# Two feature products and a small network: tile 1 in two transfers, layer 1 of all blocks behind the last product

## The chip, the cores and the metric

The kernel runs on one core of a Trainium2 chip. The metric is the device time of one execution in microseconds (us). Before the change the median of three runs is 118.86 us (118.08, 118.86 and 119.22).

## The reference

Two feature matrices, white and black, each 512 x 5120, are multiplied with the same weight matrix and clipped to 0..1. A small network of 32, 32 and 1 outputs follows.

```python
wh = jnp.clip(white_features @ W_ft.T, 0.0, 1.0)      # W_ft: 256 x 5120
bh = jnp.clip(black_features @ W_ft.T, 0.0, 1.0)
x = jnp.concatenate([wh, bh], axis=1)                 # 512 x 512
x = jax.nn.relu(x @ W1.T + b1)                        # W1: 32 x 512
x = jax.nn.relu(x @ W2.T + b2)                        # W2: 32 x 32
return (x @ W3.T + b3) * side_to_move[:, None]        # W3: 1 x 32
```

Everything is float32.

## The kernel before

**Tiles.** The 5120 inputs are cut into 40 tiles of 128. A tile is 128 partitions by 1280 columns: 256 weight columns, 512 white columns (one for each position of the batch) and 512 black ones. Its transfer carries 640 KB. Eight slots hold the raw tiles (`raw`), so tile 8 goes into the slot of tile 0, tile 9 into that of tile 1, and so on. SyncE (SP) issues all these transfers on one queue, in the order of the tiles (lines 219 to 232). Tile 0 comes in two transfers (512 columns, then 768), with a semaphore for each; every other tile comes in one. The list `ARRIVALS` (line 60) names the tiles that come in several transfers and their columns, and `COMES_IN` (line 61) tells for each piece of work which of the transfers it waits for. From tile 8 on, an issue waits until the slot's old tile has been split.

**Split.** TensorE works on rounded values, so each tile is split in two: ScalarE (ACT) copies `raw` into `high` with rounding (line 266), and VectorE (DVE) computes `low` = `raw` - `high` (line 311). A product is then made of three: high by high, high by low, low by high. Tiles 0 to 3 are split in pieces, weights, white and black by themselves; the weights of these four are rounded on VectorE (line 356). Tiles 4 to 7 are split whole.

**Products.** TensorE (PE) accumulates four blocks, two halves of the 256 outputs by two sides, in four banks `acc`. Tiles 0 to 3 are multiplied in pieces (`tile_in_pieces`, products on line 438): first white high by high and low by high, then the same for black, then the products with the low features. From tile 8 on the tiles go in pairs, whose kinds stand in the string `PAIRS`. A pair of kind C is split with one VectorE instruction over both tiles (line 384) and multiplied plainly, 12 products of 512 columns to a tile. Pairs of kind S use a scheme with seven products in place of eight; for these VectorE also makes sums of the tiles (lines 328 to 348) and splits them (line 374), and the products go by lines 482 to 484 into further banks `p`. In one pair of kind D a part of the split is done by a transfer that adds. Pair 4 (tiles 8 and 9) is S, pairs 5 and 6 (tiles 10 to 13) are C, pair 11 (tiles 22 and 23) is C again.

**The end.** The last pair (tiles 38 and 39) is multiplied block by block (`grouped`, line 536): blocks 0, 1 and 2 one after the other, and block 3 in two halves of 256 columns. After each, VectorE adds what the seven-product pairs left (`finish`, line 407) and clips (line 410). Layer 1 (`layer1`, line 546) multiplies a clipped block with its part of W1, in four quarters of the batch, each waiting for its quarter to be clipped. Four products of the program stand as eight rows in the trace, since a float32 product is recorded as two. Layer 1 of block 0 stands between blocks 2 and 3, layer 1 of block 1 between the two halves of block 3, layer 1 of blocks 2 and 3 behind these. Then come bias, layer 2 (line 571), layer 3 (line 576) and the store.

Order on each engine is the order written in the program; engines meet at semaphores only.

Of the kernel before, what the change touches and what calls it, by code (L numbers as in the profile page):

```python
# [16 lines left out]
BATCH = 512  # L17
IN = 5120
H = 256
# [4 lines left out]
ROW = H + SIDES * BATCH  # L24
# [4 lines left out]
GROUPS = SIDES * HB  # L29
# [18 lines left out]
BLACK = slice(H + BATCH, ROW)  # L48
# [8 lines left out]
PIECES = [[W_COLS, slice(H, H + BATCH // 2), slice(H + BATCH // 2, H + BATCH), BLACK]] \  # L57
    + [[W_COLS, WHITE, BLACK]] * (FINE - 1) + [[WHOLE]] * (RING - FINE)

ARRIVALS = [[slice(0, H + BATCH // 2), slice(H + BATCH // 2, ROW)]]  # L60
COMES_IN = [[0, 0, 1, 1]]

PARAMS_AFTER = 2 * RING
EXTRA = sum(len(p) for p in PIECES) - RING
# [42 lines left out]
def feature_net_kernel(  # L107
# [22 lines left out]
    with ctx:  # L130
# [6 lines left out]
        def sem(name):  # L137
            return ctx.enter_context(nc.semaphore(name))
# [34 lines left out]
        last_halves = ((HALVES[0], p7), (HALVES[1], p6))  # L173

        piece_loaded = [[sem(f"piece_loaded{t}_{i}") for i in range(len(a))] for t, a in enumerate(ARRIVALS)]
        raw_loaded = [sem(f"raw_loaded{s}") for s in range(RING)]
# [18 lines left out]
        l1_done = sem("l1_done")  # L195
# [8 lines left out]
        def loaded(t):  # L204

            turn, s = divmod(t, RING)
            return (turn if s < len(ARRIVALS) else turn + 1) * 16

# [4 lines left out]
        def quarter(q):  # L213
            return slice(q * QUARTER, (q + 1) * QUARTER)

        def parts(q):
            return slice(q * L, (q + 1) * L)

        @block.sync
        def _(sync):  # L220
            for s, arrivals in enumerate(ARRIVALS):
                for i, cols in enumerate(arrivals):
                    sync.dma_start(raw[:, s, cols], packed_v[:, s, cols]).then_inc(piece_loaded[s][i], 16)  # L223
            for s in range(len(ARRIVALS), RING):
                sync.dma_start(raw[:, s, :], packed_v[:, s, :]).then_inc(raw_loaded[s], 16)
            for t in range(RING, KT):

                sync.wait_ge(low_ready, split_through(t - RING))
                if transferred(t - RING):

                    sync.wait_ge(negated, transfers_through(t - RING))
                sync.dma_start(raw[:, t % RING, :], packed_v[:, t, :]).then_inc(raw_loaded[t % RING], 16)

            sync.wait_ge(row_done, 1)
            sync.dma_start(out, out_sb[:, :]).then_inc(out_stored, 16)
            sync.wait_ge(out_stored, 16)
# [27 lines left out]
        def _(act):  # L264
            def split_high(s, cols):
                nc.scalar.activation(high[:, s, cols], raw[:, s, cols], ACT.Copy).then_inc(high_ready, 1)  # L266

            for s in range(RING):
                for i, cols in enumerate(PIECES[s]):
                    if s < FINE and i == 0:  # L270
                        continue
                    act.wait_ge(piece_loaded[s][COMES_IN[s][i]] if s < len(ARRIVALS) else raw_loaded[s], 16)
                    split_high(s, cols)
# [35 lines left out]
        def _(dve):  # L309
# [42 lines left out]
            for s in range(RING):  # L352
                for i, cols in enumerate(PIECES[s]):
                    if s < FINE and i == 0:
                        dve.wait_ge(piece_loaded[s][0] if s < len(ARRIVALS) else raw_loaded[s], 16)
                        nc.vector.tensor_copy(high[:, s, cols], raw[:, s, cols]).then_inc(weights_rounded, 1)  # L356
# [71 lines left out]
        def _(pe):  # L428
# [101 lines left out]
            def grouped(g, to, cols=slice(0, BATCH), first=False):  # L530

                side, hb = divmod(g, HB)
                for s in (RING - 2, RING - 1):
                    for w, x in ((high, high), (high, low), (low, high)):
                        x_cols = slice(H + side * BATCH + cols.start, H + side * BATCH + cols.stop)
                        last = nc.tensor.matmul(to[:, cols], w[:, s, hb * P:(hb + 1) * P], x[:, s, x_cols],  # L536
                                                start=first, stop=(w is low and s == RING - 1))
                        first = False
                return last

            def layer1(g):

                for q in range(QUARTERS):

                    pe.wait_ge(clip_done, g * QUARTERS + q + 1)
                    last = nc.tensor.matmul(l1_ps[parts(q), 0:QUARTER], w1_sb[:, g, :],  # L546
                                            clipped[:, g, quarter(q)],
                                            start=(g == 0), stop=(g == GROUPS - 1))
                return last
# [9 lines left out]
                grouped(g, acc[g]).then_inc(group_done, 1)  # L559

            pe.wait_ge(shared_made, GROUPS + 1)
            layer1(0)
            for i, (cols, bank) in enumerate(last_halves):
                grouped(GROUPS - 1, bank, cols, first=True).then_inc(group_done, 1)
                layer1(i + 1)
            layer1(GROUPS - 1).then_inc(l1_done, 1)

            bias(l2_ps, b2_row, P)

# [39 lines left out]
```

## Time and profile before

| | |
|---|---|
| time of the runs (median; lowest to highest) | 118.86 us; 118.08 to 119.22 us |
| time of the profiled execution | 118.14 us |
| its span | 116.3 us |
| TensorE busy | 111.7 us, 96% of the span |
| VectorE busy | 101.6 us, 87% |
| ScalarE busy | 65.4 us, 56% |
| granted TensorE clock | 1.0 of full speed in all 40 slices |

The span is what the trace covers; 1.84 us of the profiled execution's time lie outside it. Times in the rows are microseconds from the start of the span. A row of the timeline may stand for several instructions in a row (x2, x12); its second number is then the time that all of them take together. What stands in square brackets is how long the engine was idle before the row, and what ended that.

### The profile page before, as it was taken

How to read it: one execution, taken by the hardware profiler on the slowest of the kernel's cores; microseconds unless marked ns; L12 is line 12 of the kernel's file. 1: busy time of each engine (PE TensorE's matmuls, PEld its weight loads, DVE VectorE, ACT ScalarE, POOL GpSimd, SP SyncE). 2: the span in 40 equal slices, each digit the busy share in tenths (PEclk: the TensorE clock that was granted, in tenths of full speed). 3: DMA queues.
4: the chain of work that ended last, by engine and by line, in shares of the span. 5: the costliest groups of instructions: out<-in, count | busy, mean ns of one | idle time of the engine just before them, and what ended most of it. 6: DMA issues, size and time to landing. Idle time of an engine off the chain costs nothing.

```text
span 116.3 us, 1385 instructions
## 1 busy us (share of the span) xinstructions
PE 111.7 (96%) x518; PEld 89.6 (77%) x518; DVE 101.6 (87%) x119; ACT 65.4 (56%) x63; POOL 10.7 (9%) x25
## 2 busy tenths in 40 slices
PE   5979999999999999999999999999999999999983
PEld 2558888888888888888888888888888888888650
DVE  0549799899999999999999999999999999916841
ACT  4435786689999905907999229249807990000000
POOL 1000000000033000299500000000000000000000
PEclk9999999999999999999999999999999999999999
DMA  3999999999879999999774999934900000000000
GB/s 94 353 338 403 417 423 419 418 409 416 345 241 323 281 284 364 423 416 335 231 228 76 405 412 421 377 125 79 335 37 0 0 0 0 0 0 0 6 0 1
DMA packets 6718, 27.44 MB, mean 236 GB/s; under 512 B 1184, under 2 KB 1192, under 8 KB 6712
## 3 DMA queue, kind: packets, MB, share of 16 engines
q1 hardware_dynamic: 5912, 26.22, 59.5%
q0 software_dynamic: 800, 1.14, 5.1%
q8 instruction: 4, 0.07, 0.3%
q14 instruction: 2, 0.02, 0.0%
HBM read 27.35 MB, written 0.00 MB: 235 GB/s over the span
## 4 chain that ended last, share of the span: by engine, by line
PE 90%; DMA 5%; DVE 1%; SPq 1%; ACT 1%; issue 1%; DVEq 0%
PE acc L438 54%; PE p L483 5%; PE p L484 5%; PE p L482 5%; DMA raw<-packed 5%; PE acc L483 4%; PE acc L482 4%; PE acc L484 4%; PE acc L536 4%; PE p L536 2%; PE p L546 1%; SPq L223 1%; ACT high L266 1%; PE p L571 0%; DVE clipped L407 0%
## 5 line engine op out<-in xcount | busy, mean ns | idle before, releaser
L266 ACT ACTIVATE high<-raw 128x1280 fp32r<-128x1280 f32 (+3 forms) x45 | 44.6, 1041 | 8.4 <-DMA raw<-packed 8.2
L438 PE MATMUL acc<-high 128*128 128x512 f32 (+1 forms) x98 | 30.3, 391 | 1.0 <-ACT high L266 1.0
L311 DVE TENSOR_TENSOR low<-raw,high 128x1280 fp32r<-128x1280 f32 (+3 forms) x31 | 28.2, 947 | 1.8 <-ACT high L266 1.4
L438 PE MATMUL acc<-high,low 128*128 128x512 f32 (+1 forms) x98 | 29.8, 385 | 0.0
L292 ACT ACTIVATE sums_high<-sums 128x1280 fp32r<-128x1280 f32 x14 | 17.9, 1276 | 21.1 <-DVE sums L336 15.9
L438 PE MATMUL acc<-low,high 128*128 128x512 f32 (+1 forms) x98 | 29.0, 385 | 0.0
L438 PEld LDWEIGHTS acc<-high 128*128 128x128 f32 x98 | 18.3, 190 | 5.6 <-DVE high L356 1.7
L384 DVE TENSOR_TENSOR low<-raw,high 128x2560 fp32r<-128x2560 f32 x8 | 22.2, 2811 | 0.0
L438 PEld LDWEIGHTS acc<-high,low 128*128 128x128 f32 x98 | 18.3, 188 | 3.7
L438 PEld LDWEIGHTS acc<-low,high 128*128 128x128 f32 x98 | 18.1, 188 | 3.7
L374 DVE TENSOR_TENSOR sums_low<-sums,sums_high 128x1280 fp32r<-128x1280 f32 x14 | 20.2, 1478 | 0.0
L328 DVE TENSOR_TENSOR sums<-raw 128x1024 f32<-128x1024 f32 x7 | 8.5, 1214 | 0.4 <-DMA raw<-packed 0.4
L484 PE MATMUL p<-sums_high,sums_low 128*128 128x512 f32 x21 | 8.2, 390 | 0.0
L483 PE MATMUL p<-sums_low,sums_high 128*128 128x512 f32 x21 | 8.2, 389 | 0.0
L482 PE MATMUL p<-sums_high 128*128 128x512 f32 x21 | 8.2, 389 | 0.0
L322 DVE TENSOR_TENSOR sums<-sums,raw 128x512 f32<-128x512 f32 (+1 forms) x14 | 6.2, 479 | 0.0
L322 DVE TENSOR_TENSOR sums<-raw,sums 128x512 f32<-128x512 f32 (+1 forms) x14 | 6.2, 478 | 0.0
L257 POOL DMA_DIRECT2D low<-packed x2 | 1.9, 970 | 33.3 <-ACT low L281 33.3
L482 PEld LDWEIGHTS p<-sums_high 128*128 128x128 f32 x21 | 3.9, 188 | 0.8
L484 PEld LDWEIGHTS p<-sums_high,sums_low 128*128 128x128 f32 x21 | 3.9, 188 | 0.8
L483 PEld LDWEIGHTS p<-sums_low,sums_high 128*128 128x128 f32 x21 | 3.9, 188 | 0.8
L356 DVE CAST high<-raw 128x256 fp32r<-128x256 f32 x4 | 1.2, 290 | 3.8 <-DMA raw<-packed 3.8
(78 smaller groups left out, 100.4 us busy)
## 6 DMA issues: line engine op xcount, KB each, us to landing
raw<-packed SPq DMA_DIRECT2D x39, 640.0 KB, 7.7
low<-packed POOLq DMA_DIRECT2D x2, 512.0 KB, 9.2
raw<-packed SPq DMA_DIRECT2D x1, 384.0 KB, 3.5
raw<-packed SPq DMA_DIRECT2D x1, 256.0 KB, 2.7
w_sb<-w1t POOLq DMA_DIRECT2D x1, 64.0 KB, 5.4
w_diag<-w2t POOLq DMA_DIRECT2D x4, 4.0 KB, 3.8
w_diag<-w3t POOLq DMA_DIRECT2D x4, 0.1 KB, 3.7
b_col<-b POOLq DMA_DIRECT2D x4, 0.1 KB, 4.1
```

Of the source, the lines that this page charges most:

```text
L266: nc.scalar.activation(high[:, s, cols], raw[:, s, cols], ACT.Copy).then_inc(high_ready, 1)
L292: nc.scalar.activation(sums_high[:, b, cols], sums[:, b, cols], ACT.Copy).then_inc(sums_high_ready, 1)
L311: nc.vector.tensor_tensor(low[:, s, cols], raw[:, s, cols], high[:, s, cols].bitcast(f32), ALU.subtract).then_inc(low_ready, 1)
L322: nc.vector.tensor_tensor(dst, in0, in1, op).then_inc(sum_made, 1)
L328: nc.vector.tensor_tensor(t13, raw[:, u:u + 2, BLACK], raw[:, u, BOTH].rearrange("p (i n) -> p i n", i=2), ALU.subtract).then_inc(sum_made, 1)
L374: nc.vector.tensor_tensor(sums_low[:, b, cols], sums[:, b, cols], sums_high[:, b, cols].bitcast(f32), ALU.subtract).then_inc(sums_low_read ...
L384: nc.vector.tensor_tensor(low[:, su:su + 2, :], raw[:, su:su + 2, :], high[:, su:su + 2, :].bitcast(f32), ALU.subtract).then_inc(low_ready, 2)
L438: return nc.tensor.matmul(acc[side * HB + hb][:, cols], w[:, s, hb * P:(hb + 1) * P], x[:, s, start + cols.start:start + cols.stop], start ...
L482: nc.tensor.matmul(to[:, :], w_high, x_high, start=first, stop=False)
L483: nc.tensor.matmul(to[:, :], w_high, x_low, start=False, stop=False)
L484: return nc.tensor.matmul(to[:, :], w_low, x_high, start=False, stop=stop)
L536: last = nc.tensor.matmul(to[:, cols], w[:, s, hb * P:(hb + 1) * P], x[:, s, x_cols], start=first, stop=(w is low and s == RING - 1))
```

## The change

Two things. Tile 1 comes in two transfers, weights and white (768 columns) in the first, black (512 columns) in the second, and the work on its weights and white waits only for the first. And layer 1 of blocks 0 and 1 is moved behind both halves of block 3, so that the layer 1 of all four blocks is one run of products.

```diff
-ARRIVALS = [[slice(0, H + BATCH // 2), slice(H + BATCH // 2, ROW)]]
-COMES_IN = [[0, 0, 1, 1]]
+ARRIVALS = [[slice(0, H + BATCH // 2), slice(H + BATCH // 2, ROW)], [slice(0, H + BATCH), BLACK]]
+COMES_IN = [[0, 0, 1, 1], [0, 0, 1]]
...
             pe.wait_ge(shared_made, GROUPS + 1)
-            layer1(0)
-            for i, (cols, bank) in enumerate(last_halves):
+            for cols, bank in last_halves:
                 grouped(GROUPS - 1, bank, cols, first=True).then_inc(group_done, 1)
-                layer1(i + 1)
-            layer1(GROUPS - 1).then_inc(l1_done, 1)
+            for g in range(GROUPS):
+                last = layer1(g)
+            last.then_inc(l1_done, 1)
```

On the queue of SP the start of the program changes so, the rows being transfers with their partitions and columns (line 223 issues tiles in several transfers, line 225 whole tiles):

```order
 L223 DMA raw<-packed 128x512
-L223 DMA raw<-packed 128x768
-L225 DMA raw<-packed 128x1280 x7
+L223 DMA raw<-packed 128x768 x2
+L223 DMA raw<-packed 128x512
+L225 DMA raw<-packed 128x1280 x6
```

One transfer is added ahead of tile 2, and the six transfers of tiles 2 to 7 stand one place further back.

On TensorE, at the end, the program before has this order, from the last products of block 2 on (line 536 is a product of the last pair, with `acc` or `p` the bank that it goes to; line 546 is layer 1, with `w_sb` its weights):

```order
L536 MATMUL acc<-high,low 128x512
L546 MATMUL p<-clipped,w_sb 32x128 x4
L536 MATMUL p<-high 128x256
L536 MATMUL p<-low,high 128x256
L536 MATMUL p<-high,low 128x256
...
L546 MATMUL p<-clipped,w_sb 32x128 x8
L553 MATMUL p<-ones_row,b_row 128x128
L571 MATMUL p<-l_sb,w_diag 128x128
```

and the changed one this:

```order
L536 MATMUL acc<-high,low 128x512
L536 MATMUL p<-high 128x256
L536 MATMUL p<-low,high 128x256
L536 MATMUL p<-high,low 128x256
...
L546 MATMUL p<-clipped,w_sb 32x128 x16
L553 MATMUL p<-ones_row,b_row 128x128
L571 MATMUL p<-l_sb,w_diag 128x128
```

Two runs of four layer-1 products have moved from in front of either half of block 3 to behind the second half; nothing has been added or taken away on TensorE. The orders of VectorE, ScalarE and GpSimd are as they were.

## Rows read from the trace of the kernel before

**Rows 1.** Chain that ended last: start, duration (us), what; beginning and end.
```profile
1.67 6.11 DMA raw<-packed
...
108.82 0.36 PE p L546 x8
...
110.08 0.35 PE p L546 x8
...
112.26 0.41 PE p L546 x4
```

**Rows 2.** Timeline, ScalarE: start, duration, operation, idle before and its releaser.
```profile
7.80 1.15 ACT L266 ACTIVATE high<-raw 128x512 fp32r<-128x512 f32 x2 [2.18 <-DMA raw<-packed]
9.50 1.15 ACT L266 ACTIVATE high<-raw 128x512 fp32r<-128x512 f32 x2 [0.55 <-DMA raw<-packed]
...
19.26 0.74 ACT L266 ACTIVATE high<-raw 128x640 fp32r<-128x640 f32 x1 [0.30 <-DMA raw<-packed]
20.84 1.28 ACT L266 ACTIVATE high<-raw 128x1280 fp32r<-128x1280 f32 x1 [0.84 <-DMA raw<-packed]
```

**Rows 3.** Timeline, TensorE, tiles 0, 1 and 2.
```profile
6.70 1.10 PE L438 MATMUL acc<-low,high 128*128 128x256 f32 x6
...
8.57 0.70 PE L438 MATMUL acc<-high 128*128 128x512 f32 x2 [0.77 <-ACT high L266]
...
11.41 0.62 PE L438 MATMUL acc<-high 128*128 128x512 f32 x2
```

**Rows 4.** Timeline, VectorE, where its unbroken work begins and pairs 5, 11 and 16.
```profile
20.92 1.23 DVE L328 TENSOR_TENSOR sums<-raw 128x1024 f32<-128x1024 f32 x1 [0.43 <-DMA raw<-packed]
...
28.95 5.55 DVE L384 TENSOR_TENSOR low<-raw,high 128x2560 fp32r<-128x2560 f32 x2
...
59.09 8.28 DVE L384 TENSOR_TENSOR low<-raw,high 128x2560 fp32r<-128x2560 f32 x3
...
83.34 2.81 DVE L384 TENSOR_TENSOR low<-raw,high 128x2560 fp32r<-128x2560 f32 x1
```

**Rows 5.** Timeline, TensorE, first products of pair 5 and of pair 11.
```profile
32.49 0.62 PE L438 MATMUL acc<-high 128*128 128x512 f32 x2
...
63.09 0.62 PE L438 MATMUL acc<-high 128*128 128x512 f32 x2
```

**Rows 6.** Stretches: busy time of PE, PEld, DVE, ACT, POOL; clock; DMA share; GB/s.
```profile
3.50:4.00 0.50, 0.50 (x3) 0.01 (x1) 0.47 (x2) 0.38 (x1) 0.00 (x0) 1.00 1.02 385
6.50:7.00 0.50, 0.50 (x5) 0.45 (x4) 0.00 (x0) 0.00 (x0) 0.00 (x0) 1.00 0.82 236
14.00:20.00 6.00, 6.00 (x28) 4.98 (x27) 5.49 (x4) 4.69 (x5) 0.00 (x0) 1.00 1.02 423
```

**Rows 7.** Issues: SP's first two in the timeline; one by size and time to landing.
```profile
0.75 0.87 SPq L223 DMA_DIRECT2D raw<-packed  x2
...
raw<-packed SPq DMA_DIRECT2D x1, 256.0 KB, 2.7
```

**Rows 8.** Timeline, VectorE, end of block 2 and the two halves of block 3.
```profile
109.65 0.43 DVE L410 TENSOR_SCALAR clipped<-clipped 128x512 f32<-128x512 f32 x1
110.12 0.42 DVE L407 TENSOR_TENSOR clipped<-p,shared 128x256 f32<-128x256 f32 x1
...
110.65 0.29 DVE L410 TENSOR_SCALAR clipped<-clipped 128x256 f32<-128x256 f32 x1
...
111.38 0.42 DVE L407 TENSOR_TENSOR clipped<-p,shared 128x256 f32<-128x256 f32 x1 [0.44 <-PE p L536]
111.91 0.29 DVE L410 TENSOR_SCALAR clipped<-clipped 128x256 f32<-128x256 f32 x1
```

**Rows 9.** Timeline, TensorE, the last product of block 3 and layer 1.
```profile
111.06 0.28 PE L536 MATMUL p<-high,low 128*128 128x256 f32 x1
...
111.27 0.63 PE L546 MATMUL p<-clipped,w_sb 128*32 128x128 f32 x12
...
112.26 0.41 PE L546 MATMUL p<-clipped,w_sb 128*32 128x128 f32 x4 [0.36 <-DVE clipped L410]
```

## The prediction, on record before the result

> **What bounds the kernel now.** I began with the chain of waits, read from its end backwards, because only work on that chain can give time back. It is TensorE nearly all the way, from its first product of tile 1 to the end of the last pair. TensorE waits for something else in two places, and the two parts of the change aim at one each.
>
> The first is tile 1. The chain runs through a transfer that is under way for 6.11 us [rows 1]. ScalarE starts on tile 1 at 7.80 us, after 2.18 us of waiting for that transfer [rows 2]. TensorE has finished tile 0 at 6.70 + 1.10 = 7.80, and starts tile 1 at 8.57 after 0.77 us of idleness that ends with ScalarE's rounding [rows 3]. The reader is to see that 8.57 - 7.80 = 0.77 us is what lies between a landing and the first product that it allows.
>
> The second is the end: TensorE's layer-1 products stand in the chain between the products of block 3, and the last layer-1 products wait 0.36 us for VectorE's clip [rows 1, 9].
>
> Then I asked what is late next if TensorE runs earlier. For that I compared, for each piece of work that TensorE takes from VectorE, when VectorE finishes and when TensorE starts. VectorE works without a pause from 20.92, where it waited 0.43 us for the landing of tile 9, far into the kernel [rows 4]. So its times don't depend on when TensorE did tile 1. At pair 5 it is closest: the first of the two splits from 28.95 takes 2.81 (the single one of pair 16 shows this time) and ends at 31.76, and TensorE starts on that tile at 32.49 [rows 4, 5]. From the end of an instruction of VectorE to TensorE's start I take 0.06, from the clip that ends at 111.91 + 0.29 = 112.20 and the product at 112.26 [rows 8, 9]. So the slack is 32.49 - 31.76 - 0.06 = **0.67 us**. At pair 11 it is wider, 63.09 - (59.09 + 2.81) - 0.06 = 1.13 [rows 4, 5].
>
> **Part one: tile 1 in two transfers.** Weights and white are 768 of 1280 columns. If their transfer lands by 7.80 - 0.77 = 7.03, TensorE goes from tile 0 to tile 1 without a stop and gains 0.77; as the last product's end overlaps the next one's start by some 0.16 (two products take 0.62, one more than half of it), at most 0.93. Will it land by then? Tile 1's landing is late because the stream is slow just there: between 6.5 and 7.0 the core's transfers moved 236 GB/s, against 423 between 14 and 20 [rows 6]. 40% of the bytes of tile 1 need no longer be there. At 423 GB/s those 262 KB are 0.62 us, at 236 they are 1.11. That puts the landing between 6.69 and 7.18, around the 7.03 that is needed; at the later end the gain is 0.93 - 0.31 = 0.62. At worst both pieces sit behind the same slow engines and the gain is nothing. I take that the first lands in time for at least 0.6, since the slow rate stands right there.
>
> Black then lands about where the whole tile landed, 7.80, and may be multiplied at 8.57. TensorE has four white products to do first: two take 0.70 at most, so four from 7.64 reach 8.55. So the second transfer holds up nothing, or hundredths. Tile 2 has landed at 9.50 and may begin at 9.50 + 0.77 = 10.27; TensorE would want it at 11.41 - 0.93 = 10.48 [rows 2, 3]. That leaves 0.21 us of cover.
>
> What does it add? One issue on SP, 0.87 / 2 = 0.43 us [rows 7], ahead of tiles 2 to 7. Tile 1 spends 6.11 us between issue and landing [rows 1], and tiles 8 and 9 land 20.84 - 19.26 = 1.58 apart [rows 2], the time of 655 KB at 415 GB/s: the stream is full, so issues 0.43 later wait less in the queue and land as before. Shorter runs cost some rate: the stretch with runs of 2 and 3 KB moved 385 GB/s, that with runs of 5 KB 423 [rows 6]; 655 KB are 1.70 or 1.55, so 0.15 more, and nothing more at the low end, since the early stretch with long runs was no faster. I take 0.10, nearer the upper end, as tile 1 has just these run lengths. Tiles 2 to 9 then land 0.10 later. That is inside the cover at tile 2, and it moves VectorE's unbroken work by 0.10. So TensorE reaches pair 5 and can be at most 0.67 - 0.10 = **0.57** earlier than before; what it had gained beyond that becomes a wait there. SP's next issues, from tile 8 on, wait for splits of slots that come no later. GpSimd's queue isn't touched.
>
> A transfer's fixed price speaks against the split. The smallest feature transfer, 256 KB, took 2.7 us from issue to landing [rows 7]; at 385 GB/s its bytes are 0.68, so 2.0 are not bytes. Whole tiles land 1.58 apart, less than that, so here the fixed part lies beside the transfer ahead of it and I count none of it. The Trainium skill, "DMA: Bandwidth & Descriptors", section "Anatomy of one DMA", has such a price (about 2.0 us each, fitted on GpSimd's path) and in "Bandwidth" the rule to batch transfers to 1 MiB or more; by it this split would lose, and 2.0 paid in series would give the third rival's time. The trace's spacing of 1.58 disagrees with paying it in series.
>
> **Part two: layer 1 behind the last product.** The products are the same in number. Two runs of layer 1, 0.36 and 0.35 [rows 1], leave the stretch before the end of block 3, so its last product comes 0.71 earlier: 111.06 becomes 110.35. VectorE is then the later one. It ends block 2 at 109.65 + 0.43 = 110.08 and the first half of block 3 at 110.65 + 0.29 = 110.94, as before, since that is when it gets there. Then it waited 0.44 for TensorE until 111.38; now it begins at 110.94 + 0.04 = 110.98, **0.40** earlier, and the last clip ends 0.40 earlier [rows 8].
>
> Behind it TensorE has 28 recorded layer-1 rows to get through before the last four: from 111.27 - 0.71 = 110.56, at 0.36 / 8 = 0.045 each, 1.26 us to 111.82. The last clip allows the last four at 112.26 - 0.40 = 111.86 [rows 1, 9]. It just fits. By the other row, 0.63 / 12 = 0.053 each, it would be 112.04, and the gain 0.22. I take 0.40, since the first row has only whole runs between other products, while the second holds the last product's end. The bounds are 0.22 and 0.40. What follows (bias, layers 2 and 3, store) is unchanged.
>
> **Sum.** 0.57 + 0.40 = 0.97. The profiled execution took 118.14, of which 116.3 are the span: 118.14 - 0.97 = 117.17. The median of the runs is 0.72 above it, their lowest 0.06 below; from the median the same gain gives 117.89. Part of the runs' spread may be late first tiles, whose effect pair 5's limit cuts off, so I put the forecast between the two, somewhat nearer the upper: **117.7 us**.
>
> **The rivals.**
> - *White lands no earlier* (0.18). The slow engines carry columns of both pieces, so the first piece ends with the second. For it: 236 GB/s with a DMA share of 0.82 means that some engines stood behind others [rows 6]. Against it: 40% of the bytes less. Only part two acts: 118.14 - 0.40 = 117.74, from the median 118.46.
> - *The limit at pair 5 doesn't bind* (0.17). In most timed runs TensorE may reach tile 1 later than in the profile while the stream is no later at tile 9; the slack is then wider, and the whole 0.93 counts. 0.93 + 0.40 = 1.33: 116.81, from the median 117.53.
> - *The stream becomes the bound, at pair 5* (0.07): slower. Each added transfer pays its fixed part in series, tile 9 lands that much later, VectorE's unbroken work with it, and TensorE stands at tile 10. It decides from a delay of 0.67 + 0.40 = 1.07 on. At 2.0 the time is 118.14 + 2.0 - 1.07 = 119.07, from the median 119.79; a loss above 1% needs more than 2.2. For it: the 2.0 of the smallest transfer. Against it: the spacing of 1.58.
> - *Layer 1 becomes the tail* (0.10). The 28 rows take longer than their cover, or the clips come later, and part two gives 0 to 0.22: 117.35 to 117.57, from the median 118.07 to 118.29.
>
> **Numbers.** My forecast has 0.48. About what a measurement of this kernel can tell from no change is 1%, here 1.19 us. The forecast's 0.97 is just under it, and runs between 118.08 and 119.22 can carry it over: of the 0.48 I give 0.17 to faster, of the second rival 0.12 of 0.17, of the others 0.05. That is 0.34 faster. Slower has half of the third rival and a little noise, 0.06. The rest, 0.60, is within 1%. The range goes from the second rival's 116.81 with a little room for my costs, 116.9, to 118.7, above the first rival's 118.46; outside it lie the third rival and parts of the second and first.
>
> **What would show it.** In the changed profile: ScalarE's first piece of tile 1 starts at 7.2 or before, and TensorE's idle 0.77 before tile 1 is below 0.2; tile 9 lands within 0.15 of 20.84; TensorE has a new short wait for VectorE's line 384 at the first product of pair 5, at about 31.9; the clips of block 3 follow each other without the idle 0.44, and the last four layer-1 rows come about 0.97 before 112.26. The prediction is wrong if white lands at 7.7 or later, if tile 9 lands more than 0.3 later, or if layer 1 ends after the last clip by more than 0.5.

## The result and the profile after

The changed kernel took **116.58 us** (median of six runs, 116.38 to 117.16), the kernel before 118.5 beside it. The ratio is 0.985 with an interval of 0.980 to 0.990: 1.8 us less (1.2 to 2.4). The forecast was 117.7, its range 116.9 to 118.7, so the time lies below the range; the gain is nearly twice the 0.97 of the sum. Ratios and intervals, here and below, leave out runs more than 1.5% above the fastest of the same kernel; medians and ranges have every run. The profiled execution took 116.47 us (span 114.7), 1.67 less than the profiled one before.

The timeline of ScalarE in the changed kernel, from tile 1 on, answers to [rows 2]:

```profile
6.16 0.63 ACT L266 ACTIVATE high<-raw 128x512 fp32r<-128x512 f32 x1 [0.69 <-DMA raw<-packed]
7.77 0.63 ACT L266 ACTIVATE high<-raw 128x512 fp32r<-128x512 f32 x1 [0.97 <-DMA raw<-packed]
9.31 1.16 ACT L266 ACTIVATE high<-raw 128x512 fp32r<-128x512 f32 x2 [0.91 <-DMA raw<-packed]
...
12.42 1.28 ACT L266 ACTIVATE high<-raw 128x1280 fp32r<-128x1280 f32 x1 [0.43 <-DMA raw<-packed]
...
20.33 1.28 ACT L266 ACTIVATE high<-raw 128x1280 fp32r<-128x1280 f32 x1 [0.84 <-DMA raw<-packed]
```

White is there at 6.16, black at 7.77, where the whole tile had come at 7.80. What the forecast had not: tile 2 comes 0.19 earlier than before and tile 9 comes 0.51 earlier (20.33 for 20.84), where 0.10 later was expected. Both differences are between one execution of each kernel.

The timeline of TensorE, at tiles 0 and 1 and at pair 5, answers to [rows 3, 5]:

```profile
6.57 1.11 PE L438 MATMUL acc<-low,high 128*128 128x256 f32 x6
7.51 0.62 PE L438 MATMUL acc<-high 128*128 128x512 f32 x2
...
8.45 0.73 PE L438 MATMUL acc<-high 128*128 128x512 f32 x2
...
31.48 0.63 PE L438 MATMUL acc<-high 128*128 128x512 f32 x2
```

Tile 1 starts at 7.51 with no idle time in front. From the start of tile 0's last run of products to the start of tile 1 it is 0.94, where it was 8.57 - 6.70 = 1.87: the stall of 0.93 is gone whole. Of the 1.06 that tile 1 starts earlier, 0.13 is tile 0 itself. Black came a little late: tile 1 takes 10.40 - 7.51 = 2.89, where in the profile of part one alone it takes 11.28 - 8.56 = 2.72; the forecast had nothing, or hundredths. At pair 5 the lead is still 32.49 - 31.48 = 1.01, not cut to 0.57.

The timeline of VectorE, first where its unbroken work begins and at pair 5 (answers to [rows 4]), then at the end (to [rows 8]):

```profile
20.41 1.23 DVE L328 TENSOR_TENSOR sums<-raw 128x1024 f32<-128x1024 f32 x1 [0.44 <-DMA raw<-packed]
...
28.43 5.55 DVE L384 TENSOR_TENSOR low<-raw,high 128x2560 fp32r<-128x2560 f32 x2
...
108.66 0.43 DVE L410 TENSOR_SCALAR clipped<-clipped 128x512 f32<-128x512 f32 x1
109.01 0.42 DVE L407 TENSOR_TENSOR clipped<-p,shared 128x256 f32<-128x256 f32 x1
109.53 0.29 DVE L410 TENSOR_SCALAR clipped<-clipped 128x256 f32<-128x256 f32 x1
109.74 0.42 DVE L407 TENSOR_TENSOR clipped<-p,shared 128x256 f32<-128x256 f32 x1
110.26 0.29 DVE L410 TENSOR_SCALAR clipped<-clipped 128x256 f32<-128x256 f32 x1
```

VectorE's unbroken work starts and runs 0.51 to 0.52 earlier, so the limit at pair 5 moved with it: 28.43 + 2.81 + 0.06 = 31.30, 0.18 ahead of TensorE. At the end, from the start of block 2's clip to the end of the last clip it is 110.55 - 108.66 = 1.89; before it was 112.20 - 109.65 = 2.55. That is 0.66, not 0.40. The lead at the start of block 2's clip is 109.65 - 108.66 = 0.99 (0.02 less than at pair 5), and 0.99 + 0.66 = 1.65, all but 0.02 of the difference of the two profiles.

The timeline of TensorE at the very end answers to [rows 9]:

```profile
108.98 0.28 PE L536 MATMUL p<-high,low 128*128 128x256 f32 x1
109.19 1.10 PE L546 MATMUL p<-clipped,w_sb 128*32 128x128 f32 x28
110.61 0.41 PE L546 MATMUL p<-clipped,w_sb 128*32 128x128 f32 x4 [0.32 <-DVE clipped L410]
```

The 28 layer-1 rows take 1.10 (0.039 each) and TensorE still waits 0.32 for the last clip: layer 1 did not become the tail.

### The profile page after: what moved, and what is told of

It reads as the page before. It is cut to its first block, busy times and chain, and to the rows that moved or that the text cites. A ratio compares the mean times of both kernels' runs of the same rounds, so it can differ in the third digit from the quotient of the medians.

```text
span 114.7 us, 1385 instructions
## 1 busy us (share of the span) xinstructions
PE 111.1 (97%) x518; PEld 89.7 (78%) x518; DVE 101.6 (89%) x119; ACT 65.2 (57%) x63; POOL 10.8 (9%) x25
## 3 DMA queue, kind: packets, MB, share of 16 engines
q0 software_dynamic: 800, 1.14, 5.1%
## 4 chain that ended last, share of the span: by engine, by line
PE 95%; DVE 2%; issue 1%; DVEq 0%
PE acc L438 58%; PE p L484 6%; PE p L483 6%; PE p L482 6%; PE acc L484 4%; PE acc L483 4%; PE acc L482 4%; PE acc L536 4%; PE acc L434 1%; DVE clipped L407 1%; PE p L432 1%; PE p L571 0%; DVE clipped L410 0%; PE p L553 0%; PE p L546 0%
## 5 line engine op out<-in xcount | busy, mean ns | idle before, releaser
L374 DVE TENSOR_TENSOR sums_low<-sums,sums_high 128x1280 fp32r<-128x1280 f32 x14 | 20.2, 1484 | 0.0
```

What stands on the lines that cost most here:

```text
L374: nc.vector.tensor_tensor(sums_low[:, b, cols], sums[:, b, cols], sums_high[:, b, cols].bitcast(f32), ALU.subtract).then_inc(sums_low_read ...
```

## Experiments

The theory after the comparison, "A": the limit at pair 5 is real, but it sits at another time in each execution, because the landings differ from execution to execution; and at the end VectorE, which had been waiting for TensorE's products, sets the pace once these come early. The rival, "B": the split brought the whole stream forward.

**The changed kernel once more.**

> The changed kernel once more, for a second profile of its stream. Theory A (the landings of tiles 2 to 9 hang on how far the slowest transfer engines fell behind between 5 and 7 us, which differs from execution to execution and is not an effect of the split): tile 9 lands anywhere between 20.2 and 21.0 us, whatever the first profile's 20.33 was; TensorE starts tile 1 at 7.5 to 7.6. Theory B (the split itself brings the stream forward by 0.5): tile 9 again lands at 20.3 to 20.4. The time is 1.3 to 2.0 us below the kernel before under both.

116.91 us median (116.42 to 117.29), ratio 0.987 (0.982 to 0.992). In its profile tile 9 lands at 20.47, within theory A's range and 0.07 outside theory B's. TensorE starts tile 1 only at 8.48, not at 7.5 to 7.6: a miss. Its timeline:

```profile
6.11 1.05 PE L438 MATMUL acc<-high 128*128 128x512 f32 x2
6.96 0.74 PE L438 MATMUL acc<-high,low 128*128 128x512 f32 x2
7.54 1.11 PE L438 MATMUL acc<-low,high 128*128 128x256 f32 x6
8.48 0.62 PE L438 MATMUL acc<-high 128*128 128x512 f32 x2
```

No stall stands before tile 1 (8.48 - 7.54 = 0.94 again). Tile 0 itself was slow: two of its products of 512 columns take 1.05, those of tile 1 take 0.62. More on that at the end.

**Part one alone.**

```diff
 # the kernel before, with these two lines in place of its own
+ARRIVALS = [[slice(0, H + BATCH // 2), slice(H + BATCH // 2, ROW)], [slice(0, H + BATCH), BLACK]]
+COMES_IN = [[0, 0, 1, 1], [0, 0, 1]]
```

> Part one alone. Theory A: TensorE starts tile 1 at 7.5 to 7.6 and the gain at pair 5 is 0.6 to 1.1 us, cut off by the split of pair 5 if tile 9 lands at 20.9 or later; the time is 0.6 to 1.1 us below the kernel before. Theory B: tile 9 lands at 20.3 to 20.4 and the whole 1.0 is kept. The forecast on record had 0.57.

117.24 us (117.0 to 118.34), ratio 0.991 (0.987 to 0.994): 1.1 us less (0.7 to 1.5). In the profile, whose execution was one of the longer ones (117.97), tile 0 was slow again and tile 1 started at 8.56, 0.92 behind the 7.64 of tile 0's last run; the end has the old 2.55. So no stall stood there, but of the 0.6 to 1.1 expected at pair 5 the profile shows only 0.13 (32.36 for 32.49): in this execution the slow tile 0 took what the split gave. Tile 9 lands at 20.61, which theory B excludes. TensorE's rows:

```profile
7.64 1.09 PE L438 MATMUL acc<-low,high 128*128 128x256 f32 x6
8.56 0.62 PE L438 MATMUL acc<-high 128*128 128x512 f32 x2
...
32.36 0.62 PE L438 MATMUL acc<-high 128*128 128x512 f32 x2
```

**Part two alone.**

```diff
 # the kernel before, with
-            layer1(0)
-            for i, (cols, bank) in enumerate(last_halves):
+            for cols, bank in last_halves:
                 grouped(GROUPS - 1, bank, cols, first=True).then_inc(group_done, 1)
-                layer1(i + 1)
-            layer1(GROUPS - 1).then_inc(l1_done, 1)
+            for g in range(GROUPS):
+                last = layer1(g)
+            last.then_inc(l1_done, 1)
```

> Part two alone. My reading of the changed profile (VectorE had been waiting for TensorE before the first half of block 3 and overlaps instructions when it has not to wait): 0.66 us below the kernel before, the first half's addition starts 0.35 after the clip of block 2, the second's 0.21 after the clip of the first. The forecast on record: 0.40, with 0.47 and 0.33 there. The stream is that of the kernel before: by theory A tile 9 lands anywhere between 20.2 and 21.0, by theory B at 20.8 to 20.9 as in the profile of before.

117.57 us (117.06 to 119.0), ratio 0.993 (0.989 to 0.997): 0.87 less (0.4 to 1.3). VectorE's timeline at the end:

```profile
109.23 0.43 DVE L410 TENSOR_SCALAR clipped<-clipped 128x512 f32<-128x512 f32 x1
109.58 0.42 DVE L407 TENSOR_TENSOR clipped<-p,shared 128x256 f32<-128x256 f32 x1
110.10 0.29 DVE L410 TENSOR_SCALAR clipped<-clipped 128x256 f32<-128x256 f32 x1
110.31 0.42 DVE L407 TENSOR_TENSOR clipped<-p,shared 128x256 f32<-128x256 f32 x1
110.83 0.29 DVE L410 TENSOR_SCALAR clipped<-clipped 128x256 f32<-128x256 f32 x1
```

111.12 - 109.23 = 1.89 again, with 0.35 and 0.21 where I expected them. And its stream, that of the kernel before, lands tile 9 at 20.01, earlier than any split one so far. Theory B has fallen. Theory A's mechanism stands, but its range of 20.2 to 21.0 was too narrow.

**The split without the early start.** All work on tile 1 waits for both transfers.

```diff
 # part one alone, with
+                    if s == 1:
+                        act.wait_ge(piece_loaded[s][0], 16)
+                        act.wait_ge(piece_loaded[s][1], 16)
...
+                        if s == 1:
+                            dve.wait_ge(piece_loaded[s][1], 16)
```

> Tile 1 in two transfers, but all work on it waits for both, and the end as before. It keeps what the split does to the stream and takes away the early start. Theory A: nothing is gained, within 0.4 us of the kernel before; TensorE starts tile 1 at 8.4 to 8.9. Theory B: the stream still comes 0.5 earlier, but TensorE starts tile 1 as late as before, so also no gain in time, with tile 9 at 20.3 to 20.4. A third theory (the split hurts the stream by its extra issue and short runs): tile 9 0.1 to 0.3 later than before.

118.0 us (117.67 to 118.47), ratio 0.998 (0.995 to 1.001). In ScalarE's and TensorE's timelines the old stall is back:

```profile
7.75 1.15 ACT L266 ACTIVATE high<-raw 128x512 fp32r<-128x512 f32 x2 [2.25 <-DMA raw<-packed]
...
8.53 0.70 PE L443 MATMUL acc<-high 128*128 128x512 f32 x2 [0.85 <-ACT high L266]
```

So it is the early start that gains: 0.76 between the medians of part one alone and of this kernel, which ran beside it (117.24 and 118.0). A second time:

> Tile 1 in two transfers, all work waiting for both, the end as before, once more. Theory A (the split alone does nothing): within 0.4 us of the kernel before, as the first time by its interval. Rival (the split alone brings part of the gain, as the median of the first time, 0.68 below that of the kernel before, could be read): 0.5 to 0.8 below it again, beyond the interval.

118.02 us (117.64 to 118.32), ratio 0.997 (0.995 to 1.000): 0.3 less, with no change just inside the interval. The 0.5 to 0.8 of the rival are not borne out, though the interval, from 0 to 0.65, doesn't exclude the lower part of them. But in neither series is any of the 12 runs above 118.47.

**The kernel before once more**, against itself.

> The kernel before once more, timed against itself and with a second profile. It says what this comparison shows where nothing is changed (ratio 1 within its interval), and how far the landings and TensorE's start on tile 1 move between executions of the same program: theory A (each execution has its own delays of single transfer engines) expects tile 1 to land anywhere between 7.3 and 8.6, tile 9 between 20.0 and 21.0, not again at 7.80 and 20.84.

118.25 us, ratio 1.000 (0.996 to 1.004): a change of 0.5 us or more would have shown. Its runs reach from 117.61 to 120.95, five of 12 above 118.5. In its profile (117.61 us) the same program has another beginning than [rows 2, 3]; ScalarE, then TensorE:

```profile
7.26 1.16 ACT L266 ACTIVATE high<-raw 128x512 fp32r<-128x512 f32 x2 [1.51 <-DMA raw<-packed]
...
20.16 1.28 ACT L266 ACTIVATE high<-raw 128x1280 fp32r<-128x1280 f32 x1 [0.84 <-DMA raw<-packed]
```

```profile
6.84 1.10 PE L438 MATMUL acc<-low,high 128*128 128x256 f32 x6
8.04 0.70 PE L438 MATMUL acc<-high 128*128 128x512 f32 x2
```

Tile 1 lands 0.54 earlier than in the first profile of this kernel (just below the 7.3 expected), tile 9 0.68 earlier, and the stall before tile 1 is 0.26 (8.04 - 6.84 - 0.94) instead of 0.93. The timelines of the executions side by side (us; "stall" is the start of tile 1 less the start of tile 0's last run, less the 0.94 that stands without a stall; "slack" is TensorE's first product of pair 5 less the end of VectorE's first split there, less 0.06):

| execution | tile 1 (or white) | tile 9 | stall | slack |
|---|---|---|---|---|
| before, first profile | 7.80 | 20.84 | 0.93 | 0.67 |
| before again | 7.26 | 20.16 | 0.26 | 0.84 |
| part two alone | 7.39 | 20.01 | 0.54 | 1.09 |
| split, waits for both | 7.75 | 20.43 | 1.00 | 1.03 |
| split, waits for both, again | 7.34 | 20.10 | 0.53 | 0.96 |
| both parts, first profile | 6.16 | 20.33 | 0 | 0.18 |
| both parts again | 7.18 | 20.47 | 0 | 0.86 |
| part one alone | 6.55 | 20.61 | 0 | 0.77 |
| both, one block between (below) | 7.50 | 20.84 | 0.48 | 0.36 |
| both, GpSimd clips (below) | 5.67 | 19.74 | 0 | 1.53 |

In one of the five with the early start white came only at 7.50, as late as a whole tile does in others, and a stall was left. The trace has sixteen signals for the landing of each transfer: fourteen of white's had come there by 6.08, the last two at 7.05 and 7.48. That is the first rival's mechanism, in part of the executions.

**Is pair 5 the next limit at all?** The stream of the changed kernel is delayed by a transfer that nobody reads.

```diff
 # the changed kernel, with a spare buffer of 1152 (or 640) columns, and
+                if t == RING + 1:
+                    sync.dma_start(spare[:, :], packed_v[:, t, 0:1152]).then_inc(spare_loaded, 16)
                 sync.dma_start(raw[:, t % RING, :], packed_v[:, t, :]).then_inc(raw_loaded[t % RING], 16)
...
+            sync.wait_ge(spare_loaded, 16)
```

> The changed kernel with one more transfer, 1152 columns of tile 9 into a spare buffer that nobody reads, ahead of tile 9's own: 590 KB, at 415 GB/s 1.42 us. Theory (pair 5, reached through VectorE's unbroken work from tile 9's landing on, is the next limit, with 0.2 to 0.9 us of slack in the profiles of the changed kernel so far): tile 9 lands 1.4 later, VectorE's unbroken work starts 1.4 later, TensorE gets idle stretches of together 0.5 to 1.2 us at pairs 4 and 5, and the time is 0.5 to 1.2 above the changed kernel. Rival (VectorE has slack elsewhere and catches up): no idle time of TensorE there, time unchanged.

117.86 us (117.72 to 118.57), 0.95 and 1.28 above the two medians of the changed kernel. VectorE's waiting for tile 9 has grown from 0.44 to 1.87, and TensorE stands at pair 5, after two shorter waits for the sums of pair 4 (0.53 and 0.18 for its weight loads). First VectorE, then the weight loads, then the products:

```profile
22.16 1.23 DVE L333 TENSOR_TENSOR sums<-raw 128x1024 f32<-128x1024 f32 x1 [1.87 <-DMA raw<-packed]
```

```profile
28.92 0.19 PEld L487 LDWEIGHTS p<-sums_high 128*128 128x128 f32 x1 [0.53 <-DVE sums_low L379]
30.32 0.19 PEld L487 LDWEIGHTS p<-sums_high 128*128 128x128 f32 x1 [0.18 <-DVE sums_low L379]
```

```profile
33.06 0.73 PE L443 MATMUL acc<-high 128*128 128x512 f32 x2 [0.39 <-DVE low L389]
```

From the start of tile 1 to that of pair 5 TensorE needs 33.06 - 8.12 = 24.94 here, and 31.48 - 7.51 = 23.97 in the changed kernel's first profile; the ten profiles without a dose have 23.80 to 23.97. So 0.97 to 1.14 are waiting.

> The same with 640 columns, 328 KB, 0.79 us. Theory: nothing to 0.6 us above the changed kernel, by how late tile 9 lands in the execution; idle time of TensorE at pair 5 equal to 0.79 less the slack. Rival: unchanged.

117.23 us (116.91 to 117.57, four runs), 0.3 and 0.65 above the two medians; the ratio of 0.988 (0.983 to 0.994) alone would not tell it from the changed kernel. The last product of pair 4 and the first of pair 5:

```profile
31.21 0.39 PE L489 MATMUL acc<-high,sums_low 128*128 128x512 f32 x1
31.77 0.73 PE L443 MATMUL acc<-high 128*128 128x512 f32 x2 [0.18 <-DVE low L389]
```

The mechanism and the place were right, and the dose sets the wait. Products of this kind follow each other every 0.23, so pair 5 could have started at 31.44 and started 0.33 later; the 0.18 in brackets counts only from the shown end of the product before. (From tile 1 it is 31.77 - 7.62 = 24.15, 0.18 to 0.35 more than without a dose.) The limit doesn't bind in any profile without a dose.

**One block of layer 1 left between.**

```diff
 # the changed kernel, with
+            layer1(0)
             for cols, bank in last_halves:
                 grouped(GROUPS - 1, bank, cols, first=True).then_inc(group_done, 1)
-            for g in range(GROUPS):
+            for g in range(1, GROUPS):
                 last = layer1(g)
```

> The changed kernel, but layer 1 of block 0 stays between blocks 2 and 3; only that of block 1 is moved. Theory (the end is set by VectorE, which stood still for TensorE before each half of block 3 in the kernel before, and overlaps its instructions when it need not): from the start of block 2's clip to the end of the last clip 2.55 us before and 1.89 in the changed kernel; here the first half's addition starts again 0.47 after that clip starts, and the second follows 0.21 to 0.27 after the first half's clip starts, so 2.0 to 2.1. By the forecast on record (only the 0.44 of idle time is to be had) it would be the same as with both moved.

117.14 us (116.45 to 117.25), ratio 0.986 (0.980 to 0.992), too close to the changed kernel to be told apart by time. VectorE's timeline tells them apart:

```profile
109.33 0.43 DVE L410 TENSOR_SCALAR clipped<-clipped 128x512 f32<-128x512 f32 x1
109.80 0.42 DVE L407 TENSOR_TENSOR clipped<-p,shared 128x256 f32<-128x256 f32 x1
110.34 0.29 DVE L410 TENSOR_SCALAR clipped<-clipped 128x256 f32<-128x256 f32 x1
110.55 0.42 DVE L407 TENSOR_TENSOR clipped<-p,shared 128x256 f32<-128x256 f32 x1
111.07 0.29 DVE L410 TENSOR_SCALAR clipped<-clipped 128x256 f32<-128x256 f32 x1
```

0.47 stands again before the first addition, 0.21 before the second; 2.03 in all, between 1.89 and 2.55. Moving block 0's layer 1 is worth 0.14, moving block 1's 0.52.

**A version that might beat both**: GpSimd clips the first half of block 3, with a semaphore of its own for these two quarters.

```diff
 # the changed kernel, with, on GpSimd
+            gpsimd.wait_ge(half_added, 1)
+            first = clipped[:, GROUPS - 1, HALVES[0]]
+            nc.gpsimd.tensor_scalar(first, first, 0.0, 1.0, ALU.max, ALU.min).then_inc(half_clipped, 1)
...
```

Left out are VectorE's side (for the first half it adds only) and TensorE's waits for the two quarters.

> The changed kernel with the clip of block 3's first half given to GpSimd, with a semaphore of its own, so that VectorE can go from the first half's addition straight to the second's. Theory (VectorE alone sets the end): the second addition starts 0.35 us after the first instead of 0.73, and the last clip ends 0.35 to 0.4 earlier, if GpSimd needs less than about 0.8 us for 128x256; the time is 0.2 to 0.4 below the changed kernel. Rival: GpSimd is slower than that, or slows VectorE down while both work, and the end is later by what it takes beyond 0.8.

116.72 us (116.36 to 117.26), ratio 0.985 (0.980 to 0.990), like the changed kernel. VectorE and GpSimd in their timelines:

```profile
109.74 0.42 DVE L413 TENSOR_TENSOR clipped<-p,shared 128x256 f32<-128x256 f32 x1
110.07 0.41 DVE L416 TENSOR_TENSOR clipped<-p,shared 128x256 f32<-128x256 f32 x1
110.59 0.29 DVE L419 TENSOR_SCALAR clipped<-clipped 128x256 f32<-128x256 f32 x1
```

```profile
110.26 1.07 POOL L266 TENSOR_SCALAR clipped<-clipped 128x256 f32<-128x256 f32 x1 [53.67 <-DVE clipped L413]
```

VectorE's last clip does end earlier, 110.88 - 109.40 = 1.48 after the start of block 2's clip for 1.89. But GpSimd needs 1.07 and ends 1.93 after it. The rival was right; nothing is gained.

## Why the prediction was wrong

- **The stall at tile 1**: right in kind, and in the profile in size (0.93 of at most 0.93). What I took from one execution as the kernel's is one of its draws: the stall of the undivided tile was 0.93, 0.26 and 0.54 in three profiles. That the two profiles first compared show it go from 0.93 to 0 is luck in part: against the second profile of the kernel before (117.61 us) the changed one's 116.47 would be 1.14 less, not 1.67.
- **"Tiles 2 to 9 then land 0.10 later", and so 0.57 at pair 5**: the step that failed most. The limit exists (both doses show it), but its time came from one landing at 20.84, the latest of the ten profiles without a dose (one other equals it). Landings at 20.01 to 20.84 without the split and 19.74 to 20.84 with it show no price of 0.10, and a spread eight times as large. In the changed profile pair 5 took nothing, and 1.01 came through: the second rival's case. I had priced that rival by TensorE's lateness, with the stream as it was. In this profile it came by an earlier stream: with the split of pair 5 ending at 31.76 again, TensorE could have started there at 31.82, and 0.34 of the 1.01 would have been lost. In the profiles of the changed kernel once more and of part one alone it came as I had priced it, with TensorE late at tile 1 (8.48 and 8.56) and a slack of 0.86 and 0.77.
- **"VectorE ... as before, since that is when it gets there"**: false, and so 0.40 for 0.66. In [rows 8] the addition of the first half starts at 110.12, 0.04 after the clip before it ends, and shows no idle time; I took it for busy. But TensorE's last product of that half ended at 110.08 too (its row stands below). That VectorE waited for it is shown by the two runs that move only TensorE's work: with one block of layer 1 left between, the 0.47 before the first addition stays and the second wait goes; with none, both go. Freed of TensorE, VectorE starts the next instruction 0.08 before the end that the profile shows for the last one (109.01 against 108.66 + 0.43). [Rows 4] had shown this overlap: two splits of 2.81 take 5.55, not 5.62. The Trainium skill says the same of profiled latencies ("Perfetto Trace Analysis", section "Optimizing Scalar/DVE Operations": the half with the write's acknowledgement overlaps with the next instruction), and the trace agrees, with these 0.08 and 0.07. So from the start of a clip to the next addition it is 0.35 for 0.47 at the first half, and 0.21 for the 0.33 I had set at the second: twice 0.12 that the forecast lacked, and with 0.02 of rounding and spacing the 0.26 from 0.40 to 0.66. TensorE's part was mis-sized too, without effect on this sum. From block 2's last product to block 3's it is 108.98 - 107.44 = 1.54, for 111.06 - 108.43 = 2.63: 1.09 less, not 0.71, so a run of layer 1 had cost about 0.55 and not 0.36. With 0.71 the last product would have ended some 0.1 before VectorE came to it.

```profile
109.80 0.28 PE L536 MATMUL p<-high,low 128*128 128x256 f32 x1
```

- **Layer 1 as the tail**: rightly held unlikely; the 28 rows took 1.10, less than the 1.26 I had set.
- **The split's own price**: rightly small; with all work waiting for both transfers the time is 0.2 and 0.3 us lower by the ratios, and no change lies inside both intervals.
- **The range** began at the second rival's 116.81, with 0.40 for the end, and 0.09 of room made it 116.9. With 0.66 there the rival stands at 116.55, within 0.03 of the 116.58 measured; with the same room the range would still have begun at 116.64.

The parts add: 1.1 and 0.87 alone are 1.96, both together 1.78 and 1.59, within the intervals.

What stays open: why the landings differ. What makes a landing late is shown by the sixteen signals. Of tile 1 before, twelve came from 5.71 to 6.21 and the last four at 7.01, 7.09, 7.62 and 7.78; with part two alone fifteen came by 6.25 and the last at 7.36. ScalarE starts with the last one (at 7.80 and 7.39). So the few parts that lag set the landing, and the rate of the whole stream doesn't tell it. The page's GB/s lines of the kernel before and of the changed one fit this. The first five slices are 4.67 MB up to 14.5 us before and 4.52 MB up to 14.3 us after, 4.61 with the missing 0.2 us at 420 GB/s. So slightly less had been moved after, and yet ScalarE could start tile 4 at 12.42 instead of 12.84:

```profile
GB/s 94 353 338 403 417 423 419 418 409 416 345 241 323 281 284 364 423 416 335 231 228 76 405 412 421 377 125 79 335 37 0 0 0 0 0 0 0 6 0 1
```

```profile
GB/s 93 328 327 409 420 420 422 411 413 413 413 261 416 283 277 281 365 425 393 219 274 52 380 414 422 355 222 34 297 127 0 0 0 0 0 0 6 0 0 1
```

The Trainium skill ("DMA: Bandwidth & Descriptors", section "Why a DMA increments its semaphore by 16 and not by 1") says that a transfer runs on up to 16 engines that finish independently. The trace agrees, with sixteen signals as far apart as 5.71 and 7.78. Which engine falls behind and why, no run here shows. Nor is it shown why the kernels with a split tile 1, even without its early start, had no run above 118.5 (but for one of 118.57 with the larger dose), where the kernel before has several.

## What to carry to other kernels

A slack that one execution shows between two engines is a draw when one of them hangs on transfers: take the landing from several executions before a gain is cut off by it. An engine without idle time in the profile may still be waiting, when its start coincides with another engine's end; compare the spacing with an unbroken stretch of the same instructions. Small products put between larger ones can cost more than their own time: here about 0.55 for eight rows that take 0.31 in an unbroken run (8 x 0.039).

## What the runs showed of the hardware

TensorE's pace in tile 0 differs between executions of the same program. Seven products of zeros come first, from 1.20 on, the same in all twelve profiles; the four last take 1.91 (about 0.43 apart for 512 columns, the pace of 1.2 GHz). The first products of tile 0 keep that pace until the granted clock rises. The clock's records in the trace, at 1.00 (2.4 GHz), begin at 4.65 in the changed kernel's first profile and at 7.21 in its second. In the first, two products of 256 columns take 0.74 at 4.05 and 0.40 at 5.35. In the second, two of 512 columns still take 1.05 at 6.11 and 0.74 at 6.96, and tile 0's last run, from 7.54, takes 1.11 as in the first.

The tables of stretches hide this: they show 1.00 in every row of the first 12 us of all twelve profiles, as they count time that no record covers as full speed. So do the first of [rows 6] and the 40 slices of the page before, whose records begin at 4.46.

Over the twelve profiles the records begin between 4.32 and 7.21. Where they begin at 7.10, 7.14 and 7.21, tile 1 starts at 8.56, 8.42 and 8.48 with no stall before it; in the changed kernel's first profile it is 7.51. This is as much as the whole stall that the split removes. In such an execution the split has less to remove: a whole tile that lands between 7.26 and 7.80 lets TensorE start between 8.03 and 8.57, which is hardly later. The two profiled executions of the changed kernel differ by 0.78 us (116.47 and 117.25), and their starts of pair 5 by 0.82 (31.48 and 32.30). Why the clock rises at another time in each execution, no run here shows.
